# The landmark stage: scores in two halves, values one tick later

### Which function is being tuned?

```python
h = (x - mu) * jax.lax.rsqrt(var + 1e-05) * ln_w + ln_b
q, k, v = jnp.split(h @ w_qkv, 3, axis=-1)          # then split to heads
q_l = q.reshape(b, HEADS, M, l, DIM_HEAD).mean(3)   # landmarks: means of l=4 tokens
k_l = k.reshape(b, HEADS, M, l, DIM_HEAD).mean(3)
sim2 = jnp.einsum('bhid,bhjd->bhij', q_l, k_l)
sim3 = jnp.einsum('bhid,bhjd->bhij', q_l, k)
attn2 = jax.nn.softmax(sim2, -1)
attn3 = jax.nn.softmax(sim3, -1)
attn3 @ v
```

### What was edited?

The scores, their maxima and the exponentials of an image are cut into two halves of two pairs. A half of the scores waits for the exponentials of the same two pairs of the image before, no longer for all eight. Scores and maxima of image n move from tick n+1 to the end of tick n; the exponentials stay in tick n+1, and stand between the copies on ACT. The transposed activations of the next image move from the start of a tick to the end of the one before. The product with v, and its copy, move from image n-2 to image n-3, for which p3T gets a second buffer. The waits around v_ps are redrawn for the new order. No operation is added but the second instruction of each maximum, and the arithmetic is the same.

```diff
--- before.py
+++ after.py
@@ -642,7 +642,7 @@
         rs = [sb(f"rs{i}", [P, 2 * LP]) for i in range(2)]
         p3 = [sb(f"p3{i}", [P, LP, TOK]) for i in range(2)]
         p2 = [sb(f"p2{i}", [P, LP, LM]) for i in range(2)]
-        p3T = sb("p3T", [P, 2, 2, 2, P])
+        p3T = [sb(f"p3T{i}", [P, 2, 2, 2, P]) for i in range(2)]
         rsum, rmax, cmax = sb("rsum", [P, LP]), sb("rmax", [P, LP]), sb("cmax", [P, LP])
         yT = sb("yT", [P, P])
         cr, crr = sb("cr", [P, 2]), sb("crr", [P, 2])
@@ -693,11 +693,12 @@
 
         @block.tensor
         def _(pe):
-            def sims(n):
-                pe.wait_ge(s["qlx_done"], n + 1)
-                pe.wait_ge(s["k_done"], n + 1)
-                at_least(pe, s["pair_done"], LP * n)
-                for j in range(LP):
+            def sims(n, g):
+                if g == 0:
+                    pe.wait_ge(s["qlx_done"], n + 1)
+                    pe.wait_ge(s["k_done"], n + 1)
+                at_least(pe, s["pair_done"], LP * (n - 1) + 2 * g + 2)
+                for j in range(2 * g, 2 * g + 2):
                     r = slice(32 * j, 32 * j + 32)
                     m = pe.matmul(sim_ps[:, j, 0:LKEYS], qlx[n % 2][r, :, :].rearrange("p h m -> p (h m)"), kc[n % 2][r, :],
                                   start=True, stop=True)
@@ -711,8 +712,7 @@
                 m.then_inc(s["hT_ready"], 1)
 
             def transpose_p3(n, g):
-                if g == 0:
-                    pe.wait_ge(s["pair_done"], LP * n + LP)
+                pe.wait_ge(s["pair_done"], LP * n + 2 * g + 2)
                 at_least(pe, s["p3T_done"], 2 * n + g)
                 for jj in range(2):
                     for c in range(2):
@@ -722,7 +722,7 @@
             def column_sums(n):
 
                 pe.wait_ge(s["at_done"], n + 1)
-                pe.wait_ge(s["qlx_done"], min(n + 2, IMGS))
+                pe.wait_ge(s["qlx_done"], min(n + 3, IMGS))
                 at_least(pe, s["col_done"], n)
                 for jj in range(2):
                     for q in range(2):
@@ -737,50 +737,56 @@
                 pe.matmul(qk_ps[:, LKEYS:LKEYS + LM], w[:, 0:P], hT[n % 2][:, TOK:LKEYS], start=True, stop=True).then_inc(s["k_ready"], 1)
 
             def project_q(n):
+                at_least(pe, s["q_done"], n)
                 pe.matmul(ht_ps[:, TOK:2 * TOK], w[:, 0:P], hT[n % 2][:, 0:TOK], start=True, stop=True).then_inc(s["q_ready"], 1)
 
             def values(n):
                 pe.wait_ge(s["p3T_done"], 2 * n + 2)
                 at_least(pe, s["y_done"], n)
+                at_least(pe, s["v_done"], min(n + 3, IMGS))
                 for j in range(LP):
                     for c in range(2):
                         m = pe.matmul(v_ps[32 * j:32 * j + 32, 256:384], vals(n)[:, c, 32 * j:32 * j + 32],
-                                      p3T[:, j // 2, j % 2, c, :], start=(c == 0), stop=(c == 1))
+                                      p3T[n % 2][:, j // 2, j % 2, c, :], start=(c == 0), stop=(c == 1))
                 m.then_inc(s["yT_ready"], 1)
 
             def project_v(n):
                 at_least(pe, s["v_done"], n)
-                at_least(pe, s["y_done"], n - 2)
+                at_least(pe, s["yT_done"], n - 2)
+                at_least(pe, s["y_done"], n - 3)
                 for c in range(2):
                     m = pe.matmul(v_ps[:, P * c:P * c + P], hT[n % 2][:, P * c:P * c + P], w[:, 2 * P:3 * P], start=True, stop=True)
                 m.then_inc(s["v_ready"], 1)
 
             def transpose_y(n):
                 pe.wait_ge(s["yT_done"], n + 1)
-                at_least(pe, s["v_done"], min(n + 3, IMGS))
+                at_least(pe, s["y_done"], n)
+                pe.wait_ge(s["v_done"], min(n + 4, IMGS))
                 pe.transpose(v_ps[:, 384:512], yT[:, :], ident[:, :]).then_inc(s["y_ready"], 1)
 
             pe.wait_ge(s["c_loaded"], CONSTS)
+            transpose_h(0)
             for n in TICKS:
-                if live(n - 1):
-                    sims(n - 1)
-                if live(n):
-                    transpose_h(n)
                 if live(n - 2):
                     transpose_p3(n - 2, 0)
                 if live(n - 3):
-                    transpose_y(n - 3)
-                if live(n - 2):
-                    transpose_p3(n - 2, 1)
-                if live(n - 2):
-                    column_sums(n - 2)
+                    values(n - 3)
                 if live(n):
                     project_k(n)
                     project_q(n)
                 if live(n - 2):
-                    values(n - 2)
+                    transpose_p3(n - 2, 1)
                 if live(n):
                     project_v(n)
+                    sims(n, 0)
+                if live(n - 2):
+                    column_sums(n - 2)
+                if live(n - 3):
+                    transpose_y(n - 3)
+                if live(n):
+                    sims(n, 1)
+                if live(n + 1):
+                    transpose_h(n + 1)
 
         @block.vector
         def _(dve):
@@ -804,11 +810,12 @@
                 dve.wait_ge(s["rsum_ready"], n + 1)
                 dve.tensor_tensor(rmax[:, :], rmax[:, :], rsum[:, :], ALU.max).then_inc(s["rmax_done"], 1)
 
-            def maxima(n):
-                dve.wait_ge(s["sim_ready"], n + 1)
+            def maxima(n, g):
+                q = slice(2 * g, 2 * g + 2)
+                dve.wait_ge(s["sim_ready"], 2 * n + g + 1)
                 at_least(dve, s["pair_done"], LP * (n - 1))
-                dve.tensor_reduce(nm[n % 2][:, 0, :], sim_ps[:, :, 0:TOK], X, ALU.max, negate=True).then_inc(s["nm_ready"], 1)
-                dve.tensor_reduce(nm[n % 2][:, 1, :], sim_ps[:, :, TOK:LKEYS], X, ALU.max, negate=True).then_inc(s["nm_ready"], 1)
+                dve.tensor_reduce(nm[n % 2][:, 0, q], sim_ps[:, q, 0:TOK], X, ALU.max, negate=True).then_inc(s["nm_ready"], 1)
+                dve.tensor_reduce(nm[n % 2][:, 1, q], sim_ps[:, q, TOK:LKEYS], X, ALU.max, negate=True).then_inc(s["nm_ready"], 1)
 
             def scale_y(n):
                 dve.wait_ge(s["y_ready"], n + 1)
@@ -828,7 +835,7 @@
 
             def spread_ql(n):
                 dve.wait_ge(s["k_done"], n + 1)
-                at_least(dve, s["sim_ready"], n - 1)
+                at_least(dve, s["sim_ready"], 2 * (n - 1))
                 dve.tensor_tensor(qlx[n % 2][:, :, :], qk_ps[:, LKEYS:LKEYS + LM].unsqueeze(1).to_broadcast([P, 2, LM]),
                                   hmask[:, :].unsqueeze(2).to_broadcast([P, 2, LM]), ALU.mult).then_inc(s["qlx_done"], 1)
 
@@ -839,8 +846,6 @@
 
             def copy_y(n):
                 dve.wait_ge(s["yT_ready"], n + 1)
-                if n + 2 < IMGS:
-                    dve.wait_ge(s["v_ready"], n + 3)
                 at_least(dve, s["y_ready"], n)
                 dve.tensor_copy(yT[:, :], v_ps[:, 256:384]).then_inc(s["yT_done"], 1)
 
@@ -861,24 +866,24 @@
             for n in TICKS:
                 if live(n - 2):
                     reciprocals(n - 2)
-                if live(n - 3):
-                    scale_y(n - 3)
-                if live(n - 1):
-                    maxima(n - 1)
                 if live(n):
                     mean_h(n)
                 if live(n - 2):
                     row_sums(n - 2)
-                if live(n) and live(n + 1):
+                if live(n + 1):
                     norm(n + 1)
+                if live(n - 3):
+                    copy_y(n - 3)
                 if live(n):
                     spread_ql(n)
+                    copy_v(n)
+                    maxima(n, 0)
                 if live(n - 2):
                     column_max(n - 2)
-                if live(n - 2):
-                    copy_y(n - 2)
+                if live(n - 3):
+                    scale_y(n - 3)
                 if live(n):
-                    copy_v(n)
+                    maxima(n, 1)
 
             dve.wait_ge(s["rmax_done"], IMGS)
             dve.wait_ge(s["col_done"], IMGS)
@@ -898,13 +903,12 @@
 
             def copy_p3(n, g):
                 act.wait_ge(s["p3T_ready"], 2 * n + g + 1)
-                if g == 0:
-                    at_least(act, s["yT_ready"], n)
-                act.activation(p3T[:, g], pt_ps[:, :, :, :], ACT.Copy).then_inc(s["p3T_done"], 1)
+                at_least(act, s["yT_ready"], n - 1)
+                act.activation(p3T[n % 2][:, g], pt_ps[:, :, :, :], ACT.Copy).then_inc(s["p3T_done"], 1)
 
             def copy_k(n):
                 act.wait_ge(s["k_ready"], n + 1)
-                at_least(act, s["sim_ready"], n - 1)
+                at_least(act, s["sim_ready"], 2 * (n - 1))
                 at_least(act, s["kl_done"], n - 1)
                 act.activation(kc[n % 2][:, :], qk_ps[:, 0:LKEYS], ACT.Copy).then_inc(s["k_done"], 1)
 
@@ -913,13 +917,14 @@
                 at_least(act, s[f"q_stored{n % 2}"], 16 * (n // 2))
```

(23 more changed lines are left out.)

### What did one profiled run look like?

How to read it: one execution, slowest core, us unless ns; L and a number is a source line. 1 busy time by engine, 2 the same in 40 slices (tenths; PEclk the granted TensorE clock), 3 DMA queues, 4 the chain that set the end, 5 groups by cost and what they waited for, 6 DMA issues and landing times. The chain is left out here.

```text
span 1742.7 us, 43118 instructions
## 1 busy us (share of the span) xinstructions
PE 1346.0 (77%) x16382; PEld 1075.4 (62%) x16382; DVE 942.2 (54%) x2397; ACT 845.9 (49%) x2146; POOL 696.1 (40%) x792
## 2 busy tenths in 40 slices
PE   5898888994776767768899999799722984869970
PEld 2566666663444444444889889688622874759870
DVE  2665666674344443432678778688620551735542
ACT  1555555563445554443455555255423763646650
POOL 2443344442222222210547547122124277575436
PEclk9998999996667685679989889899855997989995
DMA  3000000001000000002700000111031332435432
GB/s 44 20 26 25 24 25 25 24 13 51 13 13 13 13 13 13 10 10 68 213 3 4 4 3 4 33 31 29 11 107 50 90 107 87 127 111 153 130 106 68
DMA packets 144441, 83.32 MB, mean 48 GB/s; under 512 B 39105, under 2 KB 139009, under 8 KB 144257
## 3 DMA queue, kind: packets, MB, share of 16 engines
q1 hardware_dynamic: 127616, 59.75, 12.4%
q0 software_dynamic: 8192, 16.79, 3.3%
q10 hardware_dynamic: 8448, 4.20, 0.8%
HBM read 35.60 MB, written 40.89 MB: 44 GB/s over the span
## 5 line engine op out<-in xcount | busy, mean ns | idle before, releaser
L1159 POOL TENSOR_TENSOR pi_base<-pi_wy,pi_lin 128x320 f32<-128x320 f32 x192 | 159.2, 867 | 155.2 <-ACT pi_lin L1124 155.2
L524 POOL TENSOR_TENSOR wa_sc<-wa_sc,wa_mx 128x1024 f32<-128x1024 f32 x64 | 121.7, 1901 | 205.7 <-DVE wa_mx L339 205.7
L1807 POOL DMA_INDIRECT x_sorted<-moe_vn,moe_idx x128 | 124.6, 974 | 126.6 <-DVE moe_idx L1730 88.5
L1753 DVE SCALAR_TENSOR_TENSOR moe_act<-moe_g,moe_ws,moe_sil 128x256 f32<-128x256 f32 x184 | 80.4, 479 | 163.6 <-ACT moe_sil L1603 156.2
L1815 POOL DMA_INDIRECT moe_gb<-y_sorted,moe_idx x128 | 122.7, 958 | 105.5 <-DMA y_sorted<-moe_yo 48.6
L1548 PE MATMUL moe_y<-moe_ws,moe_act 128*128 128x128 f32 x736 | 101.0, 282 | 51.3 <-DVE moe_yo L1760 51.2
L1548 PEld LDWEIGHTS moe_y<-moe_ws,moe_act 128*128 128x128 f32 x736 | 98.3, 197 | 59.5 <-DVE moe_act L1753 54.3
L1123 ACT ACTIVATE pi_w<-pi_ps 128x256 f32<-128x256 f32 x192 | 88.8, 462 | 86.8 <-PE pi_ps L1064 86.8
L1139 DVE SCALAR_TENSOR_TENSOR pi_cub<-pi_ps,pi_wy 128x320 f32<-128x320 f32 x192 | 94.4, 492 | 62.6 <-ACT pi_lin L1124 43.5
L1064 PE MATMUL pi_ps<-pi_wy 64*64 64x80 f32 x3072 | 111.5, 229 | 4.8 <-issue 4.8
L1070 PE MATMUL pi_ps<-pi_cub,pi_w 64*64 64x80 f32 x3072 | 111.3, 229 | 4.4 <-issue 4.4
(11 more groups left out here) (222 smaller groups left out, 3192.1 us busy)
## 6 DMA issues: line engine op xcount, KB each, us to landing
x_sorted<-pi_zeros SPq DMA_DIRECT2D x8, 1472.0 KB
moe_xr<-x_sorted SPq DMA_DIRECT2D x92, 128.0 KB
y_sorted<-moe_yo SPq DMA_DIRECT2D x92, 128.0 KB, 1.8
wa_x_in<-in_x ACTq DMA_DIRECT2D x16, 256.0 KB, 2.8
wa_kx<-wa_kT SPq DMA_DIRECT2D x256, 16.0 KB
q_scratch<-lm_qs SPq DMA_DIRECT2D x32, 128.0 KB
at_qT<-q_scratch SPq DMA_DIRECT2D x32, 128.0 KB, 2.0
out<-keep_t SPq DMA_DIRECT2D x32, 128.0 KB, 2.2
```

Of the source, the lines that this page charges most:

```text
L524: pool.tensor_tensor(sc[u][:, :, :], sc[u][:, :, :], mx[u][:, :].unsqueeze(2).to_broadcast([P, HEADS, E]), ALU.subtract).then_inc(s["sub_d ...
L1159: pool.tensor_tensor(base[i][:, :, :], wy[i][:, :, :], lin[i][:, :, :], ALU.subtract).then_inc(s[f"base_done{i}"], 1)
L1807: pool.indirect_dma_start(out=x_sorted[c][:, :], out_offset=bass.IndirectOffsetOnAxis(ap=idx[:, k, CT * c + T:CT * c + T + 1], axis=0), in ...
```

### How long did it take before?

| what | value |
|---|---|
| time, median of 3 | 1759.75 us (1743.37 to 1763.45) |
| the profiled execution's own time | 1744.47 us |
| its span in the profile | 1742.7 us |
| mean granted TensorE clock over the span | 0.851 |
| busy: TensorE matmul, DVE, ACT, POOL | 1346.0, 942.2, 845.9, 696.1 us |
| landmark scores: first and last start | 421.7 and 763.5 us |

### What did the forecast say?

The landmark stage was taken as bound by a loop through three engines; removing waits of 1.46 and 1.35 us cuts ticks from 11.04 to 8.2 us, 32 x 2.8 = 90 us, so 1759.75 becomes 1670 us, between 1642 and 1706.

### Faster or slower?

Change in run time: -8.1%.

The changed kernel took 1612.07 us (median of 4, 1606.03 to 1616.02) against 1755.31 us for the kernel before (4 runs, 1743.37 to 1763.45): a ratio of 0.9186, 95% interval 0.9119 to 0.9253. It is faster by 143 us, well beyond the 90 us forecast.

What follows compares the result with a forecast made beforehand.

Steps and rivals of the forecast that it cites:

- What bound the stage: Landmark stage: no engine is full; a loop through TensorE, ACT and DVE sets the tick of 11.04 us.
- the two waits: TensorE in each landmark tick: 1.46 us for the last exponential and 1.35 us for the mean go, leaving 8.2 us.
- the clock's term: Landmark stage: TensorE's own work is 7.8 us a tick at clock 0.73; denser work may raise it, giving a little more.
- the second halves: Scores and maxima cut in two: no work added beyond small fixed costs, given no size.
- The worst case that the prediction named: Landmark stage: TensorE at its lower level throughout, 11.4 us a tick, about 1772 us; slower by over 1% had chance 0.03.

### Why the forecast of 1670 us fell short

The prediction said that two waits of TensorE, 1.46 us for the last exponential and 1.35 us for the mean, would leave each tick (one step of the stage's pipeline), so that ticks of 11.04 us would become 8.2 us, 90 us in all, near the 7.8 us that it took for TensorE's own work. The kernel gained 143 us, ticks became 6.66 us, and the 1612 us lay below the range of 1642 to 1706.

**What bound the stage: right.** No engine was full, and the tick was a chain through ScalarE, TensorE and VectorE: exponentials, scores, maxima, mean, projections, copies, exponentials again. With discarded matmuls put into TensorE's gaps in the old order, TensorE still waited behind them, 0.61 us for the last exponential and 0.17 us for the mean.

**That the two waits would go: near in the sum, right for only one of them.** Over the stage TensorE's idle time fell by 78 us (100.1 to 21.9), where two waits of 2.81 us in 31 ticks make 87. The wait for the last exponential, 52.6 us, went whole; that for the mean only fell, from 31.5 to 20.1 us; in return waits of 16.0 us for the copy of the transposed exponentials went, which the prediction did not count.

**The step that failed: the clock's term.** The prediction set TensorE's 7.8 busy us a tick, measured at a mean granted clock of 0.73, beside its 8.2 us as if they were a floor, and called a higher clock worth "a little more". At a granted clock of 1.00 TensorE is busy for 5.89 us of a tick, and for 5.1 us with the scores in one piece as before the change. Its busy time in the stage fell by 58 us, with as many matmuls. A floor read at a low clock isn't one: the waits that were to be removed were what held the clock low. This is shown, not only argued. With the old order kept and the gaps filled by matmuls whose results are thrown away, the clock went to 1.00, ticks fell to 9.63 us and the kernel took 45 us less, although it did more. With the new order but scores and maxima in one piece, the gap was made longer by putting the mean behind other work on VectorE: the clock fell from 1.00 to 0.77 and the time rose from 1618.6 to 1722.0 us.

**A smaller term that missed the other way: the second halves.** The prediction put them at "small fixed costs". On TensorE half the scores take as long as all of them, 0.81 against 0.82 us at the higher level, so the second half adds about 0.74 us to each tick. The scores' busy time in the stage rose from 33.9 to 50.1 us although the clock was higher; the other matmuls' fell by 75 us, which leaves the 58.

**What the new order is made of.** Each row but the first changes the row above it:

| kernel | tick, us | time, us |
|---|---|---|
| before | 11.04 | 1747 to 1755 |
| gaps filled with discarded matmuls (clock 1.00) | 9.63 | 1706.05 |
| the mean ahead of the maxima, next image's transposes a tick early, discarded matmuls only ahead of the scores (clock 1.00) | 8.11 | 1657.81 |
| the changed kernel but for the halves, nothing discarded (clock 1.00) | 6.96 | 1618.64 |
| the changed kernel | 6.66 | 1612.07 |

The third row without its discarded matmuls stayed at a granted clock of 0.67, with ticks of 9.66 us, and took 1703.4 us.

The fourth tick is (634.3 - 418.6) / 31, its start included; steady it is 6.74 us, against 6.48 us in the changed kernel. The step from the third row to the fourth moves the scores to the end of the tick before their exponentials, places exponentials and copies anew on ScalarE, and moves the values a tick later; these were not tried apart. Halving the scores, the first thing that the change's name tells of, brings the least: 6.6 us, with ratios to the kernel before whose intervals overlap.

**The main cause.** The new order takes the serial chain apart, so that TensorE waits 22 instead of 100 us in the stage; with the gap of 0.59 us a tick that is left it runs at its higher level (a mean granted clock of 0.98 in the stage, before 0.70), which takes another 58 us from its busy time. The waits and the clock are one cause followed by its consequence: the discarded matmuls in the old order show that the clock alone gives 45 us, and the other 94 us (1706 to 1612) came with the order.

**The worst case that the prediction named,** TensorE at its lower level all through, didn't come about in the changed kernel. A part of it did when the mean was put behind other work: at 0.77 in the stage the kernel took 1722 us, still less than the kernel before.

**The two levels.** Before the change TensorE was granted one or the other of two levels. In the first stretch below, of the kernel before, it is the lower one, 0.50 or 1.2 GHz: there the scores of one image take 1.45 us, after TensorE had been idle 1.38 us for the last exponential. In the second it is the higher one, 1.00 or 2.4 GHz, and the next image's scores take 0.82 us.

```profile
598.77:601.00 2.23, 2.23 (x12) 1.37 (x13) 0.09 (x1) 0.12 (x1) 1.91 (x3) 0.50 0.00 0
...
610.40:612.00 1.60, 1.57 (x15) 1.09 (x15) 0.12 (x1) 0.34 (x1) 1.32 (x3) 1.00 0.00 0
```

The Trainium skill, "TensorE: Matmul & The Clock Gate", part 1 on the clock gate, says that the default state is the throttled one and that activity releases it. The runs agree that activity releases it: filling the gaps brought the granted clock to 1.00, lengthening one brought it down to 0.77.

What it is about the gaps that decides is not shown. In the new order with the scores in one piece TensorE was idle for 19.0 of 80 us, in waits of 1.25 and 0.28 us a tick, and was granted 1.00. In the old order with only the mean ahead of the maxima it was idle for 15.4 of 80 us, with waits between 0.5 and 2.1 us, and was granted 0.67. So the sum of the idle time does not settle it.

### What carries over to other kernels?

Before you call an engine's busy time a floor, look at the clock it was granted; with TensorE idle in every round and a granted clock near 0.7, reckon the busy time at the higher level as well, here 5.1 us for the same matmuls in the same form, and not 7.8. A few discarded matmuls in the gaps are a quick test of what the clock is worth, and they cost little where TensorE waits anyway: here it still waited 0.17 to 0.61 us behind them. Before you halve an operation, look at what a half takes: half the scores took as long as all of them. In a loop through several engines, start the next round's chain at the end of the round before and put short operations that another engine waits for first on their engine: here that gave far more than cutting the work into halves.

### What did the hardware show beyond that?

Short operations of VectorE got slower when GpSimd came to run beside them. The second step of the mean, 128x64, took 0.19 us in the kernel before and 0.42 us in the changed one. VectorE's timeline of the kernel before, then VectorE's and GpSimd's of the changed one:

```profile
604.48 0.19 DVE L827 TENSOR_SCALAR lm_hT<-lm_hsum 128x64 f32<-128x64 f32 x1
...
604.86 0.60 DVE L790 TENSOR_SCALAR lm_hn<-keep_t,keep_mean,keep_rr 128x128 f32<-128x128 f32 x2
```

```profile
598.52 0.42 DVE L834 TENSOR_SCALAR lm_hT<-lm_hsum 128x64 f32<-128x64 f32 x1
...
599.44 1.00 DVE L796 TENSOR_SCALAR lm_hn<-keep_t,keep_mean,keep_rr 128x128 f32<-128x128 f32 x2
```

```profile
598.28 0.61 POOL L953 TENSOR_TENSOR keep_attn<-lm_p,lm_rs 128x256 f32<-128x256 f32 x1 [3.54 <-DVE lm_rs L804]
598.85 0.64 POOL L959 TENSOR_TENSOR keep_t<-keep_t,keep_r 128x256 f32<-128x256 f32 x1
599.57 0.79 POOL L961 TENSOR_TENSOR keep_t<-keep_t,lm_b_out 128x256 f32<-128x256 f32 x1
```

In the changed kernel the mean's second step begins at 598.52 us, inside GpSimd's multiplication (598.28 to 598.89), and ends at 598.94, just after it. In the kernel before GpSimd stood idle at that point. The Trainium skill, "SBUF — State Buffer", section "SBUF: two separate sides", says that VectorE, in its instructions that use both read ports, and GpSimd share a pair of ports as an exclusive lock: the one that starts first holds it to its end and the other blocks. The trace agrees with that. Of the 32 second steps in the changed kernel the one that met no GpSimd operation took 0.20 us. The 31 others met one that had begun before them, took 0.23 to 0.42 us, and each ended about 0.05 us behind it. No run took GpSimd's work away. It stands on the path: the mean ends TensorE's one remaining wait, 0.59 us a tick, and by an estimate from these rows 0.42 - 0.19 = 0.23 us of that is this delay.
